# Two states of a slot from eight equal products, and the first norm quarter ahead of the others

### Which function is being tuned?

```python
def _layernorm(x, axis=-1, eps=1e-05):
    m = jnp.mean(x, axis=axis, keepdims=True)
    v = jnp.var(x, axis=axis, keepdims=True)
    return (x - m) / jnp.sqrt(v + eps)
...
        def _reference_tuple_inner(x, W_Q, W_K, W_V):
            S = x.shape[1]
            D = get_D(GAMMA, S)
            Q = xpos_rope(x @ W_Q, downscale=False)
            K = xpos_rope(x @ W_K, downscale=True)
            V = x @ W_V
            ret = jnp.einsum('bnd,bmd->bnm', Q, K) * D[None, :, :]
            out = jnp.einsum('bnm,bmv->bnv', ret, V)
            return (out, ret)
...
    h = _L0_tok_ref(x, ...)
    h = jnp.concatenate([jnp.broadcast_to(cls_tok, (h.shape[0], 1, h.shape[2])), h], axis=1)
    h = h + _L0_attn_ref(_layernorm(h, axis=-1), L0_attn_W_Q, L0_attn_W_K, L0_attn_W_V)
    h = h + _L0_ffn_ref(_layernorm(h, axis=-1), ...)
```

### Which lines change?

`keys_values` computes the product of each chunk by itself, four calls of 64 columns in place of two of 128 (the first chunk's values read twice) and two of 64 that accumulate on them. `states` writes the first chunk's state from the old one, and the second chunk's from the first's plus its own product, in two VectorE instructions with a wait between them; the state semaphore counts by chunks. In `first` of the first pair, quarter 0 is centred by VectorE directly after its sum (GpSimd did it), its variance comes ahead of the sum of quarter 2, centring of quarter 3 and the variance of quarter 2 go behind the first rotation, and ScalarE squares quarter 2 behind the first two reads of transposed tokens and quarter 3 behind the read of the values.

```diff
@@ gpsimd, first()
-                centre((0, 0), 0, 0)
                 centre((0, 0), 0, 1)
                 root((0, 0), 0, 0)
@@ scalar, first()
-                for q in range(LQ):
-                    square((0, 0), 0, q)
+                square((0, 0), 0, 0)
+                square((0, 0), 0, 1)
                 for n in range(2):
                     read_fill((0, 0), 0, n, ps[:, n % 4, :])
+                square((0, 0), 0, 2)
                 read_v((0, 0), 0)
+                square((0, 0), 0, 3)
@@ vector, first()
-                for q in (0, 1, 2):
-                    ln_sum((0, 0), 0, q)
+
+                ln_sum((0, 0), 0, 0)
+                centre((0, 0), 0, 0)
+                ln_sum((0, 0), 0, 1)
                 ln_var((0, 0), 0, 0)
+                ln_sum((0, 0), 0, 2)
+                ln_var((0, 0), 0, 1)
+                normalise((0, 0), 0, 0)
                 centre((0, 0), 0, 2)
-                ln_var((0, 0), 0, 1)
                 ln_sum((0, 0), 0, 3)
-                centre((0, 0), 0, 3)
-                normalise((0, 0), 0, 0)
-                ln_var((0, 0), 0, 2)
+                normalise((0, 0), 0, 1)
                 rotate((0, 0), 0)
                 first_state((0, 0))
-                normalise((0, 0), 0, 1)
+                centre((0, 0), 0, 3)
+                ln_var((0, 0), 0, 2)
@@ vector, states()
-                dve.wait_ge(s_state, at(j, NSLOT + 1, t + 1))
                 now = 2 * t % PRING
-                nc.vector.scalar_tensor_tensor(P[:, now:now + 2, :],
-                                               P[:, (2 * t - 1) % PRING:(2 * t - 1) % PRING + 1, :].broadcast_to([128, 2, D]),
-                                               GAMMA ** 256.0, ps[:, 3, 0:128].rearrange("p (c d) -> p c d", c=2),
-                                               ALU.mult, ALU.add).then_inc(s_state, 1)
+                dve.wait_ge(s_state, at(j, CH + 1, 2 * t + 1))
+                nc.vector.scalar_tensor_tensor(P[:, now, :], P[:, (2 * t - 1) % PRING, :], GAMMA ** 256.0,
+                                               ps[:, 3, 0:64], ALU.mult, ALU.add).then_inc(s_state, 1)
+                dve.wait_ge(s_state, at(j, CH + 1, 2 * t + 2))
+                nc.vector.tensor_tensor(P[:, now + 1, :], P[:, now, :], ps[:, 3, 64:128], ALU.add).then_inc(s_state, 1)
@@ tensor, keys_values()
-                pe.wait_ge(s_state, at(j, NSLOT + 1, t + 1))
+                pe.wait_ge(s_state, at(j, CH + 1, 2 * t + 1))
...
-                for u in range(2):
-                    us = slice(64 * u, 64 * u + 64)
-                    mm(ps[us, 3, 0:128].rearrange("p (c d) -> p c d", c=2), src[:, 1, 0, us],
-                       V[:, t % VRING, 0:1, us].broadcast_to([128, 2, D]), start=True, stop=False)
-                for u in range(2):
-                    us = slice(64 * u, 64 * u + 64)
-                    last = mm(ps[us, 3, 64:128], src[:, 1, 1, us], V[:, t % VRING, 1, us], start=False, stop=True)
+                for c in range(2):
+                    for u in range(2):
+                        us = slice(64 * u, 64 * u + 64)
+                        last = mm(ps[us, 3, 64 * c:64 * c + 64], src[:, 1, c, us], V[:, t % VRING, c, us],
+                                  start=True, stop=True)
                 last.then_inc(s_u, 1)
```

More of the change, by code:

```diff
@@ L1336, in involution @@
                 pe.wait_ge(s_v, at(j, NSLOT, 0))
-                pe.wait_ge(s_state, at(j, NSLOT + 1, 0))
+                pe.wait_ge(s_state, at(j, CH + 1, 0))
                 for k in range(NG + 1):
@@ L1427, in keys_values @@
                 src = qk[:, t % 2, :].rearrange("p (a c n) -> p a c n", c=2, a=2)
-                for u in range(2):
-                    us = slice(64 * u, 64 * u + 64)
-                    mm(ps[us, 3, 0:128].rearrange("p (c d) -> p c d", c=2), src[:, 1, 0, us],
-                       V[:, t % VRING, 0:1, us].broadcast_to([128, 2, D]), start=True, stop=False)
-                for u in range(2):
-                    us = slice(64 * u, 64 * u + 64)
-                    last = mm(ps[us, 3, 64:128], src[:, 1, 1, us], V[:, t % VRING, 1, us], start=False, stop=True)
+                for c in range(2):
[3 more added lines that the diff above has]
+                                  start=True, stop=True)
                 last.then_inc(s_u, 1)
             def from_state(j, t):
-                pe.wait_ge(s_state, at(j, NSLOT + 1, t + 2))
+                pe.wait_ge(s_state, at(j, CH + 1, 2 * t + 2))
                 pe.wait_ge(s_h2, at(j, NSLOT, t))
@@ L1473, in retention @@
                     if pair(j) == 0 and k in STEP_FILLS:
-                        pe.wait_ge(s_state, at(j, NSLOT + 1, k))
+                        pe.wait_ge(s_state, at(j, CH + 1, 2 * k - 1))
                         pe.wait_ge(s_h2, at(j, NSLOT, k - 3))
@@ L1521, in ffn @@
                 pe.wait_ge(s_h2, at(j, NSLOT, NSLOT))
-                pe.wait_ge(s_state, at(j, NSLOT + 1, NSLOT + 1))
+                pe.wait_ge(s_state, at(j, CH + 1, CH + 1))
                 pe.wait_ge(s_qkt, at(j, NSLOT, NSLOT))
```

### What does the profiler show before the change?

The page is one execution under the profiler, slowest core; times in us unless marked ns, Lnnn a source line. Parts: engine busy times, 40 slices in busy tenths (PEclk is TensorE's granted clock), DMA queues, the critical chain, the costliest instruction groups (busy, mean ns, idle before and its releaser), DMA issues.

```text
span 629.1 us, 21752 instructions
## 1 busy us (share of the span) xinstructions
PE 541.9 (86%) x8872; PEld 430.4 (68%) x8872; DVE 490.7 (78%) x1007; ACT 338.4 (54%) x652; POOL 357.3 (57%) x252
## 2 busy tenths in 40 slices
PE   2983289999889989999889989999889989888675
PEld 1562178876777768876767768866767768776554
DVE  1552778877988978968988978968988978969776
ACT  3752325548568834448558734448568733236444
POOL 0000666678817735778808735688808635897600
PEclk9996579999999999999999999999999999989898
DMA  6425320100143440100144431101152330000006
GB/s 214 159 73 114 53 68 23 49 3 22 65 114 75 113 91 14 59 2 33 57 108 78 124 81 30 42 3 34 64 119 60 69 68 4 2 2 2 3 2 134
DMA packets 77670, 38.18 MB, mean 61 GB/s; under 512 B 69382, under 2 KB 76166, under 8 KB 76294
## 3 DMA queue, kind: packets, MB, share of 16 engines
q1 hardware_dynamic: 77314, 36.02, 21.8%
q10 hardware_dynamic: 260, 0.78, 0.4%
HBM read 20.02 MB, written 16.78 MB: 58 GB/s over the span
## 4 chain that ended last, share of the span: by engine, by line
PE 44%; DVE 23%; issue 15%; POOL 9%; ACT 4%; DMA 3%; SPq 1%; POOLq 0%; DVEq 0%; ACTq 0%
PE pa L1396 5%; PE banks L1542 4%; PE banks L1417 4%; PE pa L1271 4%; PE banks L1407 3%; PE banks L1455 3%; PE pa L1574 3%; PE banks L1447 3%; POOL st L494 3%; DVE qk L1139 3%; DVE taps L839 3%; PE banks L1431 3%; POOL qk L526 2%; PE banks L1377 2%; PE banks L1357 2%
## 5 line engine op out<-in xcount | busy, mean ns | idle before, releaser
L494 POOL TENSOR_TENSOR st<-st,half 128x16 f32<-128x16 f32 x32 | 98.8, 3089 | 17.4 <-DVE st L811 16.7
L525 POOL TENSOR_TENSOR qk<-terms 128x256 f32<-128x256 f32 x64 | 47.8, 746 | 97.6 <-DVE terms L996 88.7
L734 ACT ACTIVATE terms<-banks,b1t 128x512 f32<-128x512 f32 x128 | 80.8, 683 | 34.2 <-PE banks L1542 34.1
L996 DVE TENSOR_TENSOR terms<-pa,trig 128x1024 f32<-128x1024 f32 x61 | 74.5, 1222 | 17.6 <-PE pa L1396 17.6
L689 ACT ACTIVATE V<-pa 128x256 f32<-128x256 f32 x61 | 23.4, 384 | 118.5 <-DVE terms L996 118.5
L489 POOL TENSOR_TENSOR xn<-X,st 128x1024 f32<-128x1024 f32 x20 | 38.0, 1902 | 64.3 <-DVE st L792 64.3
L1542 PE MATMUL banks<-xT,w1t 64*128 64x256 f32 x512 | 73.3, 406 | 1.3 <-issue 1.3
L1574 PE MATMUL pa<-w2t,terms 128*64 128x64 f32 x2048 | 72.7, 223 | 0.0
L1574 PEld LDWEIGHTS pa<-w2t,terms 128*64 128x64 f32 x2048 | 69.6, 139 | 0.1
L1396 PE MATMUL pa<-wproj,xT 64*128 64x192 f32 x488 | 58.4, 358 | 12.0 <-ACT V L689 10.0
L839 DVE TENSOR_TENSOR taps<-banks,cst 126x320 f32<-126x320 f32 (+1 forms) x104 | 45.4, 478 | 18.9 <-PE banks L1357 18.6
(11 more groups left out here) (179 smaller groups left out, 1183.1 us busy)
## 6 DMA issues: line engine op xcount, KB each, us to landing
X<-h_scratch SPq DMA_DIRECT2D x32, 256.0 KB, 4.8
out_dram<-yraw SPq DMA_DIRECT2D x32, 256.0 KB
h_scratch<-strip SPq DMA_DIRECT2D x48, 160.0 KB, 1.8
sq<-in_x_dram SPq DMA_DIRECT2D x7, 1024.0 KB, 5.3
trig<-in_position_tables_dram SPq DMA_DIRECT2D x2, 1024.0 KB, 6.2
yraw<-in_x_dram SPq DMA_DIRECT2D x1, 1024.0 KB, 8.1
cst<-in_small_constants_dram ACTq DMA_DIRECT2D x1, 759.5 KB
h_scratch<-strip SPq DMA_DIRECT2D x4, 128.0 KB, 1.7
```

The lines of the kernel that those rows point to most:

```text
L494: nc.gpsimd.tensor_tensor(st[:, q, 4, :], st[:, q, 3, :], half[:, 0:2 * CQ], ALU.pow).then_inc(s_rstd, 1)
L734: nc.scalar.activation(hid[:, k % 2, h, :, :], ps[:, 2 * (k % 2):2 * (k % 2) + 2, 256 * h:256 * h + 256], ACT.Gelu_apprx_tanh, bias=b1t[:, ...
L996: nc.vector.tensor_tensor(terms[:, 2 * ring:2 * ring + 2, :].rearrange("p t (g n) -> p t g n", g=4), src.unsqueeze(1).broadcast_to(shape), ...
```

### What were the times without the change?

| what | value |
|---|---|
| median of 3 runs | 632.99 us (631.05 to 633.77) |
| the profiled execution's own time | 631.02 us |
| its span | 629.1 us |
| PE busy | 541.9 us (86%) |
| PEld (weight loads) busy | 430.4 us (68%) |
| DVE busy | 490.7 us (78%) |
| ACT busy | 338.4 us (54%) |
| POOL busy | 357.3 us (57%) |
| chain that ended last | PE 44%, DVE 23%, issue 15%, POOL 9%, ACT 4%, DMA 3% |
| mean granted TensorE clock | 0.965 |

### What did the forecast say?

TensorE was taken to set the pace in the middle of a retention. The sum was 633.0 - 6.4 (TensorE's saving) + 2.4 (VectorE's cost) - 2.0 (the start) = 627.0 us, range 622.5 to 632.5.

### Faster or slower?

Change in run time: -0.98%.

The kernel after took 626.3 us (median of 9 runs, 623.03 to 628.24) beside 631.12 us for the kernel before (9 runs): 4.8 us less, and the ratio over all executions is 0.9902, 95% interval 0.988 to 0.9925. On another occasion it took 625.99 us beside 631.72 us, 5.7 us less, 0.9899 (0.9872 to 0.9925). The ratio is the record's figure over all executions, whose times spread over 4 to 5 us for one kernel, and not that of the two medians (0.9924 and 0.9909). The change makes the kernel 0.8 to 1% faster. The profiled execution after took 626.3 us, with a span of 624.5 us and a mean granted clock of 0.967.

A forecast was written before the change was run, and what follows sets the result against it.

The forecast's parts named there:

- Step one: In TensorE-paced retention slots, eight 64-column products were to save 0.16 us in each of 40 slots, 6.4 us less.
- Step two: In the retentions, the second state update was to occupy VectorE 0.15 us more, charged at some 16 places, 2.4 us.
- Step three: In the first norm, normalise was to start 2.5 us earlier, second rotation about 0.5 us later, leaving 2.0 us less.
- The rival: In retentions VectorE takes the pace, no TensorE saving kept, 64 slots pay 0.15 us: near 640.5 us (slower: 0.07).

### Why was the prediction right, and where its terms were off?

The prediction was 627.0 us, from 633.0: 6.0 us less, a gain of 0.95%. Measured were 626.3 us beside 631.12, and 625.99 beside 631.72: 4.8 and 5.7 us less by the medians, 1.0% by both ratios (0.9902 and 0.9899). The direction and the size are right, and two of the three mechanisms. But the close hit is in part luck: the products saved about half of what the sum gave them, VectorE's cost was nothing, and the start brought more than twice its term. With the terms as the traces have them (3.1 us for the products, nothing for the updates, 4.5 for the start) the sum is 7.6 us less and not 6.

**The main cause is two independent gains of like size.** The new order of the first norm, alone, brought 4.7 us (628.47 us against 633.17, ratio 0.9923). The eight equal products with the two state updates, alone, brought 4.7 us (628.46 us, ratio 0.9926). The products carry that half: with them and a single update, which leaves the first chunk's product out of the second chunk's state, the kernel took 629.84 us (0.9938, interval 0.9917 to 0.9958), with the two updates alone 632.33 us (0.9987, interval 0.9973 to 1.0001). In the traces the order shortened the stretch from the first token load to the first residual pass by 4.5 us (35.75 to 31.22), and products and updates the four retentions by 2.85 us (203.19 to 200.34).

**Step one, TensorE's saving (predicted 6.4 us).** The prediction took 0.16 us off each of 40 slots, because four products of 64 columns took 0.11 us in the old trace and eight were put at 0.22. The eight took 0.28 us by starts (0.38 of the chain against 0.37 + 0.12 before), so that a slot paced by TensorE went from 3.22 to 3.12 us. And the slots were too many: with the products alone seven of fifteen intervals between residual passes in the second pair shrank, by 0.09 to 0.13 us. Measured over the four retentions it is 203.19 - 200.13 = 3.1 us. The mechanism was right and both factors too large. Why eight small products take more than twice the time of four, no run here isolates: from start to start they took 35 ns each, the four 28 ns. The Trainium skill says in "TensorE: Matmul & The Clock Gate", section "Back-to-back issue gap", that in a stream of weight loads and matmuls the spacing is set by both, so that a formula from the column count alone under-counts small ones. These rows agree so far that the same 64 columns took two different times; that the weight loads are the reason, no run here shows.

**Step two, VectorE's cost (predicted 2.4 us more).** This is the step whose mechanism failed: the cost was nothing that the times resolve, 0.2 us at most in the four retentions of the traces. With the two updates alone the four retentions took 203.19 us, as before, and the whole change with one update in place of two took 625.93 us against 625.99. There are two reasons in the traces. In a slot paced by TensorE the old single update was followed by a wait of 0.18 us for the output products, and the second update fits into it: from the update to the residual pass went 239.29 - 238.82 = 0.47 us before (rows below), and 241.73 - 241.27 = 0.46 after. The occupancy of 0.20 us that the prediction took was read in a slot without that wait. In a slot in which VectorE has no idle time left the cost is real, 0.19 us (3.22 to 3.41, 3.62 to 3.81), but the next slots wait for TensorE or for GpSimd's root of 2.9 us, and there it is made up (3.22 to 3.04, 4.54 to 4.17). The prediction charged every VectorE piece of the chain as if the chain would stay the same afterwards. Duration was rightly forecast not to halve: the 128x128 update took 0.28 us and the 128x64 ones 0.22. The Trainium skill, "Perfetto Trace Analysis", section "Optimizing Scalar/DVE Operations", names a data-access overhead for each VectorE instruction, and the trace agrees: half the columns saved 0.06 of 0.28 us.

The timeline of the kernel before, a slot paced by TensorE:

```profile
238.82 0.29 DVE L1024 SCALAR_TENSOR_TENSOR P<-P,banks 128x128 f32<-128x128 f32 x1
...
239.29 0.42 DVE L1041 TENSOR_TENSOR X<-banks,X 128x256 f32<-128x256 f32 x1 [0.18 <-PE banks L1455]
```

The bracket is VectorE's idle time, ended by the output products on TensorE; the second update takes its place.

**Step three, the start (predicted 2.0 us less).** The mechanism was right: the normalising pass of quarter 0 went from 73.34 to 70.27 us though the first sum began 0.45 us later, a gain of 3.5 us in the chain where 2.5 were forecast. The one GpSimd root was put at 3.9 us from a merged row of two at 7.84 us; after, two took 5.78. The second rotation was 0.26 us later against the first (3.73 against 3.47 us), not 0.5. And 1 us more came with TensorE's clock, of which the prediction says nothing: in three of the four traces with the new order the upper level (1.00) was there from about 80 us on and not from about 86 us. There the stretch from the first token load to the first residual pass took 31.0 to 31.3 us against 35.75 before, and 32.2 us in the fourth, where the clock was at 0.50 from 80 to 85 us. Whether the new order causes the earlier rise is not shown, but none of the four traces with the old order has it.

**The rival**, that VectorE takes over the pace, so that all slots pay and TensorE's saving is lost, is shown false: with the two updates alone nothing was lost, and with products and updates the retentions kept 2.85 us of saving.

**What stays open.** The halves' ratios multiply to 0.985 and the whole measured 0.990. Part of this is the comparison: the halves were timed on one chip beside 633.17 us for the kernel before, the whole on another beside 631.72 us. In the traces the halves nearly add as far as the last residual pass (4.26 and 3.94 us, the whole 7.73); of that 7.7 us the medians show 4.8 and 5.7. The rest goes with the last 60 us, the last feed-forward block with its router. There the granted clock of a 20 us window was 0.68 to 0.74 in six of the eight traces, with tails of 61.0 to 63.3 us, and 0.97 and 0.89 in the trace of the kernel before and one of the kernel after, with tails of 59.0 and 59.6 us. The long tail came with the norm order alone, with the products alone and with the two updates alone. Executions of every kernel, the one before included, differ in mean granted clock in the same way, and with like compared to like the whole change was 7.6 to 7.8 us faster (634.2 against 626.4 us at 0.959 to 0.963); its median shows less because four of its six executions, but only three of the eleven of the kernel before, had that low mean clock. Whether the change makes that more frequent or chance did, so few executions can't tell: on the other chip the kernel before had it in 11 of 21. What lets the clock fall in the tail was not looked into.

### What carries over to other kernels?

In this kernel 64 added instructions on an engine that is busy for 80% of the span cost at most 0.2 us, because instructions after them waited for another engine: look for the idle time in front of the following instruction on that engine, and for a slower engine a slot or two later, before charging it to the path. A serial start-up chain that nothing overlaps deserves a look of its own: reordering it so that the first piece goes all the way through ahead of the others brought as much (4.7 us) as the equal products in all 64 slots. When halves are measured to see where a gain comes from, compare stages cut at the same instructions as well as total times, since one stage with a wandering clock hid 2 to 3 us here. And where the times of one kernel fall into groups, compare group with group before taking a median to be additive.

### What did the runs show of the hardware that was not expected?

- TensorE's granted clock rose at 75 us in one profile of the kernel after, stayed at 1.00 through a stretch in which TensorE was busy for 1.16 of 3 us, and was back at 0.50 from 80 to 85 us although TensorE was then busy all of the time. In the second profile of the same kernel it rose between 79 and 80 us and stayed at 1.00 through the retention's start. The two executions have the same span, 624.5 us.
- In the first of these profiles the clock was also at 0.50 for some 3 us in the last retention after TensorE had stood idle for 1.61 us; eight projections there took 1.57 us against 0.92, and one interval took 4.45 us where 3.40 to 3.41 is usual.

The rows of the last point, in the timeline after:

```profile
535.64 1.57 PE L1400 MATMUL pa<-wproj,xT 64*128 64x192 f32 x8 [1.61 <-ACT V L688]
...
540.31 0.92 PE L1400 MATMUL pa<-wproj,xT 64*128 64x192 f32 x8
```
